# Cached attention values gathered by whole blocks and brought back through memory in every phase

## The diff under test

Values are gathered by whole blocks, 3 gathers of 8 KB rows for each list in place of 11 of 2 KB. Phase 0 no longer turns them on TensorE: in all phases they are stored to v_keys in 12 transfers and read back in four parts of 8 batches, each waited for on its own. The merged values of phase 0 are no longer waited for before its first scores. x1_T has a layout in which one store writes runs of 2 KB per partition and one load brings two query rounds in runs of 4 KB. The middle phases are written out instead of looped.

```diff
-        x1_T = dram("x1_T", [2, P, ROWS])
+        x1_T = dram("x1_T", [P, PAIRS_ALL, 2, 2 * P])
-        v_keys = dram("v_keys", [P, KEYS * HD])
+        v_keys = dram("v_keys", [P, RSP * ROW_G])
+        v_keys_by_slot = v_keys.rearrange("(b g) (u q e) -> u g b q e", g=G, u=3, q=4)
...
-        def phases(eng, do):
-            do(0, False, True)
-            with eng.Fori(1, PH - 1) as ph:
-                do(ph, True, True)
-            do(PH - 1, True, False)
+        def phases(do):
+            for ph in range(PH):
+                do(ph, ph > 0, ph < PH - 1)
...
@@ sync, query rounds
-                if on(0, PAIRS):
+                if on(0, PAIRS) and r % 2 == 0:
                     if on(4):
-                        sp.wait_ge(S["q_done"], r - 3)
+                        sp.wait_ge(S["q_done"], r - 2)
-                    sp.dma_start(x1q[s4], x1_T.rearrange("c p r -> p c r")[:, :, PAIR * r:PAIR * r + PAIR]
-                                 ).then_inc(S[f"x1_in{s4}"], 16)
+                    sp.dma_start(x1q_two[s4 // 2], x1_T[:, r:r + 2].rearrange("p i c r -> p (i c r)")).then_inc(S[f"x1_in{s4 // 2}"], 16)
...
@@ sync, phases
+            def store_values(ph, eng):
+                eng.wait_ge(S["v_merged_in"], 16 * 3 * (ph + 1))
+                for u in range(3):
+                    for g in range(G):
+                        eng.dma_start(v_keys_by_slot[u, g], v_raw[:, u, ROW_G * g:ROW_G * g + ROW_G]).then_inc(S["v_stored"], 16)
+            def load_values(part, lo, hi):
                 for m in range(lo, hi):
-                    n0 = 64 * half + 64 // VP * m
+                    n0 = 32 * part + 8 * m
                     for c in range(2):
+                        sp.dma_start(vK[0:KC, c, n0:n0 + 8, :], v_keys_by_key[c * KC:c * KC + KC, n0:n0 + 8, :]
+                                     ).then_inc(S[f"v_part{part}"], 16)
...
                 else:
+                    load_values(2, 0, 4)
+                    load_x1(ph, 0)
+                    load_values(3, 0, 4)
+                    load_x1(ph, 1)
                     sp.wait_ge(S["w3_clear"], 1)
                 load_w3(ph)
                 if more:
                     sp.wait_ge(S["s_done"], ph * PB + 25)
                     load_q(ph + 1, 0)
-                    sp.wait_ge(S["v_merged_in"], 16 * RS * (ph + 2))
-                    sp.dma_start(v_keys, v_raw).then_inc(S["v_stored"], 16)
-                    sp.wait_ge(S["v_stored"], 16 * (ph + 1))
+                    for part in (2, 3):
+                        sp.wait_ge(S[f"v_part{part}"], 16 * 8 * (ph + 1))
+                    store_values(ph + 1, sp)
+                    sp.wait_ge(S["v_stored"], 16 * 3 * G * (ph + 2))
                     load_values(0, 0, 2)
...
             load_q(0, 0)
+            store_values(0, sp)
+            sp.wait_ge(S["v_stored"], 16 * 3 * G)
+            load_values(0, 0, 4)
             load_q(0, 1)
-            phases(sp, phase)
+            load_values(1, 0, 4)
+            phases(phase)
@@ gpsimd
+            for u in range(3):
+                gather_keys(0, u)
+            for u in range(3):
+                gather_values(0, u)
             pool.wait_ge(S["k_orig_in"], 16 * 3)
-            pool.wait_ge(S["v_orig_in"], 16 * RS)
             pool.wait_ge(S["merged_k_out"], 16 * WS)
+            for u in range(3):
+                gather_keys(1, u)
+            pool.wait_ge(S["v_orig_in"], 16 * 3)
             pool.wait_ge(S["merged_v_out"], 16 * WS)
+            for u in range(3):
+                gather_values(1, u)
...
                         if b == 4:
-                            if later:
-                                pool.wait_ge(S["v_stored"], 16 * ph)
-                            else:
-                                pool.wait_ge(S["vtr_done"], 16)
-                        if b == 10:
-                            pool.wait_ge(S["v_orig_in"], 16 * RS * (ph + 2))
-                        if b == 19:
+                            pool.wait_ge(S["v_stored"], 16 * 3 * G * (ph + 1))
+                        if b == 11:
+                            pool.wait_ge(S["v_orig_in"], 16 * 3 * (ph + 2))
+                        if b == 14:
                             pool.wait_ge(S["k_orig_in"], 16 * 3 * (ph + 2))
-                        for n, v0, k0 in ((0, 4, 16), (1, 10, 19)):
-                            for i in range(2 * (b - v0), min(2 * (b - v0) + 2, RS)):
-                                if i >= 0:
-                                    gather(n, 3 + i)
+                        for n, v0, k0 in ((0, 4, 7), (1, 11, 14)):
+                            if 0 <= b - v0 < 3:
+                                gather_values(n, b - v0)
                             if 0 <= b - k0 < 3:
-                                gather(n, b - k0)
+                                gather_keys(n, b - k0)
@@ tensor
             def phase(ph, later, more):
-                if not later:
-                    pe.wait_ge(S["v_merged_in"], 16 * RS)
...
-                    if not later and step < len(VTR):
-                        for n in range(sum(VTR[:step]), sum(VTR[:step + 1])):
...
-                                last = nc.tensor.transpose(bank[2 + n % 3][0:KC, d * P:d * P + P],
-                                                           v_raw[:, c * KC * HD + dd:(c + 1) * KC * HD:HD], ident[:, :])
...
-                            if later and b % 16 == 0:
-                                pe.wait_ge(S[f"v_half{b // 16}"], 32 * VP * ph)
+                            if b % 8 == 0:
+                                pe.wait_ge(S[f"v_part{b // 8}"], 16 * 8 * (ph + 1))
```

More of the change, by code:

```diff
@@ L41 @@
 UROWS = PROWS // 2
+PAIRS_ALL = ROWS // (2 * P)
 OFFS = WINDOW + BLK - 2
@@ L116, in build @@
         eps_t = sb("eps_t", [P, 1])
-        slot_idx = sb("slot_idx", [P, PH, 2 * 3 + 2 * RSP], I32)
-        slot_now = sb("slot_now", [P, 2 * 3 + 2 * RSP], I32)
+        slot_idx = sb("slot_idx", [P, PH, 2 * 3], I32)
+        slot_now = sb("slot_now", [P, 2 * 3], I32)
         kv_col = sb("kv_col", [P, 8], I32)
@@ L123, in build @@
         idx_cols = sb("idx_cols", [P, 4], I32)
-        arena = sb("arena", [P, 25600])
+        arena = sb("arena", [P, 26112])
         rows_all = arena[:, 0:12288].rearrange("p (j e) -> p j e", j=WS)
@@ L132, in build @@
         k_raw = arena[:, 0:6144].rearrange("p (u g o d) -> p u g o d", u=3, g=G, o=BLK)
-        v_raw = arena[:, 6144:11776]
-        kT = arena[:, 11776:17408].rearrange("p (b k) -> p b k", b=PB)
-        vK = arena[:, 17408:25600].rearrange("p (c n d) -> p c n d", c=2, d=HD)
+        v_raw = arena[:, 6144:12288].rearrange("p (u e) -> p u e", u=3)
+        kT = arena[:, 12288:17920].rearrange("p (b k) -> p b k", b=PB)
+        vK = arena[:, 17920:26112].rearrange("p (c n d) -> p c n d", c=2, d=HD)
         ring = sb("ring", [P, 8032])
@@ L179, in build @@
         kv_bc_i = sb("kv_bc_i", [P, 2, B], I32)
-        r_int = sb("r_int", [P, 2 * RSP + 2 * G * RSP], I32)
+        r_int = sb("r_int", [P, 2 * RSP], I32)
         n_idx_bc = sb("n_idx_bc", [P, B], I32)
@@ L191, in build @@
         x1t = [cut(1536 + 512 * s, 512).rearrange("p (c r) -> p c r", c=2) for s in range(2)]
-        x1q = [cut(at, 512).rearrange("p (c r) -> p c r", c=2) for at in (0, 512, 1536, 2048)]
+        x1q_two = [cut(at, 1024) for at in (0, 1536)]
+        x1q = [t[:, 512 * i:512 * i + 512].rearrange("p (c r) -> p c r", c=2) for t in x1q_two for i in range(2)]
         sq = [cut(2560 + 512 * s, 512) for s in range(2)]
@@ L326, in a1 @@
                     sp.wait_ge(S["x1_ready"], r - 2)
-                    sp.dma_start(x1_T.rearrange("c p r -> p c r")[:, :, PAIR * here:PAIR * here + PAIR], x1t[here % 2]
-                                 ).then_inc(S[f"x1_out{here % 2}"], 16)
+                    sp.dma_start(x1_T[:, here], x1t[here % 2]).then_inc(S[f"x1_out{here % 2}"], 16)
                 if r == 2:
@@ L373, in load_x1 @@
             def load_x1(ph, half):
[L374 to L378, removed]
+                at = (ph * PROWS + half * UROWS) // PAIR
+                for c in range(2):
+                    sp.dma_start(xT_ph[:, c, half * UROWS:(half + 1) * UROWS].rearrange("p (i r) -> p i r", i=2),
+                                 x1_T[:, at:at + 2, c, :]).then_inc(S[f"x1_unit{half}"], 16)
+            def store_values(ph, eng):
[4 more added lines that the diff above has]
+            def load_values(part, lo, hi):
                 for m in range(lo, hi):
-                    n0 = 64 * half + 64 // VP * m
+                    n0 = 32 * part + 8 * m
                     for c in range(2):
-                        sp.dma_start(vK[0:KC, c, n0:n0 + 64 // VP, :], v_keys_by_key[c * KC:c * KC + KC, n0:n0 + 64 // VP, :]
-                                     ).then_inc(S[f"v_half{half}"], 16)
+                        sp.dma_start(vK[0:KC, c, n0:n0 + 8, :], v_keys_by_key[c * KC:c * KC + KC, n0:n0 + 8, :]
+                                     ).then_inc(S[f"v_part{part}"], 16)
```

(111 more changed lines are left out.)

22 lines of the change are left out of this document (3 added, 19 removed).

## The computation

```python
x = x + L0(x, idx0, weights0)                   # x is (B, T, D) = (128, 32, 256)
# L1: H=8 query heads, G=4 key heads, HD=32, BLOCK=16, WINDOW=128, 257 blocks per batch's table
q, k = rope(rms(x @ Wq.T)), rope(rms(x @ Wk.T)); v = x @ Wv.T
k_blocks = k_blocks.at[blk, :, off, :].set(k)   # blocks are (G, 16, 32): 8 KB each
v_blocks = v_blocks.at[blk, :, off, :].set(v)
k_all, v_all = k_blocks[block_tables], v_blocks[block_tables]
allowed = (kpos <= pos) & (kpos > pos - WINDOW) # at most 11 blocks of a batch can count
o = softmax(where(allowed, q @ k_all.T * SCALE, -inf)) @ v_all
x = x + o @ Wo.T
x = x + x @ W.T + adapter(x); x = x + L3(x, idx3, weights3) + bias
```

## Baseline

| what | us |
|---|---|
| median of 3 runs | 612.36 |
| lowest, highest | 608.15, 612.45 |
| the profiled execution | 612.01 |
| its span in the trace | 610.2 |

### Profiler output for the unedited kernel

One profiled execution on the slowest core, in us unless ns is written; L12 is line 12 of the kernel. 1 busy time (PEld: TensorE's weight loads), 2 busy tenths in 40 slices (PEclk: granted clock), 3 DMA queues, 4 the chain that ended last, 5 costly groups with the idle time before them and its releaser, 6 DMA issues.

```text
span 610.2 us, 12828 instructions
## 1 busy us (share of the span) xinstructions
PE 443.0 (73%) x3649; PEld 326.9 (54%) x3649; DVE 393.3 (64%) x1427; ACT 321.2 (53%) x953; POOL 258.5 (42%) x359
## 2 busy tenths in 40 slices
PE   0031799655366577576999977995997899987997
PEld 0021687544254355454675755673575576665675
DVE  6693499988469666457655756662656774867633
ACT  1210354215223466457585767683577686788661
POOL 4049176673758115785006785106685120312000
PEclk9985799878589697679999988999898999999999
DMA  4799866769988521254657288658169547142001
GB/s 127 91 268 390 311 211 191 188 216 397 415 309 303 188 75 49 55 151 147 225 89 182 64 195 229 240 90 176 42 162 239 223 123 159 16 88 64 2 27 43
DMA packets 125633, 103.13 MB, mean 169 GB/s; under 512 B 94179, under 2 KB 112339, under 8 KB 121592
## 3 DMA queue, kind: packets, MB, share of 16 engines
q1 hardware_dynamic: 105136, 48.92, 30.1%
q0 software_dynamic: 14480, 48.52, 23.7%
q10 hardware_dynamic: 5944, 4.84, 3.4%
HBM read 88.14 MB, written 39.14 MB: 209 GB/s over the span
## 4 chain that ended last, share of the span: by engine, by line
PE 40%; DVE 15%; DMA 14%; issue 13%; ACT 8%; POOL 5%; ACTq 2%; POOLq 2%; DVEq 0%; SPq 0%
PE bank L800 9%; PE bank L753 6%; PE bank L779 6%; DMA ring<-x_T 5%; PE bank L701 4%; PE bank L734 4%; PE bank L715 3%; DVE ring L996 2%; DVE ring L986 2%; ACTq L1236 2%; POOL arena L548 2%; ACT small L1402 2%; POOLq L573 2%; DMA x_T<-ring 2%; POOL ring L574 2%
## 5 line engine op out<-in xcount | busy, mean ns | idle before, releaser
L1385 ACT ACTIVATE ring<-ring 128x176 f32<-128x176 f32 x192 | 82.8, 432 | 93.2 <-DVE ring L1136 93.1
L574 POOL TENSOR_TENSOR ring<-mask_wide,cols 128x176 f32<-128x176 f32 x128 | 63.4, 499 | 127.4 <-DVE ring L1136 106.6
L1136 DVE CUSTOM_DVE_ANT_0 ring<-bank,ring 128x176 f32<-128x176 f32 x192 | 55.6, 337 | 79.5 <-PE bank L753 64.9
L1166 DVE TENSOR_SCALAR ring<-ring 128x176 f32<-128x176 f32 x256 | 81.8, 360 | 4.6
L779 PE MATMUL bank<-ident,ring 128*88 128x128 f32 x512 | 77.2, 293 | 3.3 <-DVE ring L1166 2.4
L779 PEld LDWEIGHTS bank<-ident,ring 128*88 128x88 f32 x512 | 55.5, 130 | 24.3 <-issue 14.4
L753 PE MATMUL bank<-arena,qT_ph 32*64 32x176 f32 x1024 | 57.7, 339 | 14.5 <-issue 7.1
L800 PE MATMUL bank<-ring,arena 88*64 88x128 f32 x512 | 36.9, 288 | 28.7 <-ACT small L1402 15.2
L548 POOL DMA_INDIRECT arena<-in_L_cond_v_blocks,slot_now x44 | 45.0, 1022 | 28.4 <-PE bank L765 17.0
L640 PE MATMUL bank<-wqkv,ring 128*128 128x256 f32 x128 | 34.8, 420 | 27.2 <-ACT ring L1279 27.2
L548 POOL DMA_INDIRECT arena<-merged_v,slot_now x44 | 45.9, 1043 | 17.9 <-issue 15.2
(11 more groups left out here) (221 smaller groups left out, 903.6 us busy)
## 6 DMA issues: line engine op xcount, KB each, us to landing
v_keys<-arena SPq DMA_DIRECT2D x3, 2816.0 KB, 10.7
arena<-v_keys SPq DMA_DIRECT2D x96, 88.0 KB
block_rows<-arena POOLq DMA_DIRECT2D x3, 2048.0 KB, 9.0
arena<-block_rows POOLq DMA_DIRECT2D x3, 2048.0 KB, 12.9
x_T<-ring SPq DMA_DIRECT2D x16, 256.0 KB, 2.2
ring<-x_T SPq DMA_DIRECT2D x16, 256.0 KB, 4.7
q_T<-ring SPq DMA_DIRECT2D x16, 256.0 KB, 6.2
qT_ph<-q_T SPq DMA_DIRECT2D x8, 512.0 KB, 4.6
```

The lines of the kernel that those rows point to most:

```text
L574: g.tensor_tensor(masks[b % 8], mask_wide[:, bass.ds(at, KEYS)], cols[:, 15:16].broadcast_to([P, KEYS]), op=ALU.add).then_inc(S["mask_read ...
L1136: v.tensor_tensor_reduce(out=shifted[b % 4][:, j, :], in0=bank[j][:, KEYS * i:KEYS * i + KEYS], in1=masks[b % 8], scale=-1.0, scalar=3.0e3 ...
L1166: v.tensor_scalar(normed[b % PR][:, j, :], probs[b % PR][:, j, :], p_inv[:, 2 * b + j:2 * b + j + 1], 1.0, ALU.mult, ALU.mult).then_inc(S[ ...
L1385: s_.activation(probs[b % PR][:, j, :], shifted[b % 4][:, j, :], ACT.Exp, scale=-1.0, bias=neg_max[:, 2 * b + j:2 * b + j + 1], accum_out= ...
```

## Expected

Bounds: one x1_T load in query rounds; in phase 0 the values' turning, then GpSimd's gathers; issue at the loop's turn. Savings of 15 (phase 0), 5 (phase 1), 5 (loop) and 6 (queries), together 31 us, gave 581 us, range 565 to 597.

## On the chip

Change in run time: -5.7%.

The changed kernel takes 578.26 us (median of 4 runs, 577.37 to 580.85) against 612.4 us for the kernel before in the same comparison. The ratio is 0.9433, with a 95% interval of 0.9386 to 0.948: some 34 us less.

A forecast was written before the change was run, and what follows sets the result against it.

The forecast's parts named there:

- Phase 0, said to be 15 us shorter: Phase 0: from 110 us to about 95, with the values' turning and the GpSimd stall gone.
- The arrival near the forecast: Start of phase 0: first values read back near 230 to 235 us, wanted at about 230, costing little.
- Phase 1, 5 us: Phase 1: about 5 us less, since its GpSimd pieces hardly stretched it.
- the loop's turn, 5 us: Turn of the middle phases' loop: 5 us less, from 4.40 us of issue in one piece, 6.5 with the next.
- The query rounds, 6 us: Query rounds, loads of x1_T: 6 us less, as longer runs get a larger share of busy DMA engines.
- the shallower prefetch, feared on the other side: Query rounds, in the slower case of 620 us: queries wait for a reload that is prefetched less deep.
- The feared contention: Phase 0, slower case: 128-byte pieces share DMA engines with next gathers, each part about 10 us late; 620 us in all.

## Review

### Why the prediction was right, and where its steps were not

**The outcome and its main cause.** The kernel went from 612.4 to 578.26 us, and 581 was predicted. The main cause is the gathering of values by whole blocks, which takes 16 of 28 gathers per phase off GpSimd's queue. With gathering by heads put back alone, at its old places and with its single store, the kernel took 598.92 us: 21 of the 34 us. Against a kernel with whole blocks at those same old places (571.08 us) it is 29 us by the ratios to the kernel before. A gather holds GpSimd for 1.01 us whether its rows have 2 KB or 8 KB. With gathers by heads two stand between masks and a mask comes every 3.0 us, so the two masks of a step come every 6.0 us, where an undisturbed step takes some 4.6 us. VectorE waited 25.9 us for masks in the kernel before (17.1 in phase 0, 8.6 in phase 1), 18.7 us with gathers by heads put back, and not at all in the changed kernel. The Trainium skill, in Perfetto Trace Analysis, section "What 'DMA-bound' means", has a related case, a kernel bound by the engine that issues its DMAs, whose track is solid with DMA slices; for it large descriptors are what matter. The trace agrees in part: GpSimd's timeline shows gathers of 1.01 us with 0.16 to 0.30 us between instructions, but with a mask behind every second one, and the loss was in the masks.

The steps of a phase show where the time went. A step is two batches; each phase of the trace is cut at its first use of values (TensorE's first probabilities times values) and eight steps later (us):

| phase | kernel | to the first use of values | next eight steps | rest |
|---|---|---|---|---|
| 0 | before | 21.8 | 51.4 | 36.9 |
| 0 | changed | 21.9 | 36.5 | 36.3 |
| 0 | gathers by heads put back | 13.0 | 50.9 | 36.7 |
| 1 | before | 12.4 | 42.6 | 41.0 |
| 1 | changed | 12.5 | 38.6 | 36.3 |
| 1 | gathers by heads put back | 12.1 | 43.5 | 36.6 |
| 2 | before | 17.1 | 37.8 | 36.7 |
| 2 | changed | 12.5 | 36.9 | 36.3 |
| 2 | gathers by heads put back | 12.0 | 43.7 | 36.5 |

**The whole, by what undoing each part gave back.** The third column is the difference of the ratios to the kernel before, times 612 us. The fourth is the difference to a kernel run on the same chip and as fast as the changed one (577.16 us; it has the turning's work added on other data).

| undone alone | time, us | by the ratios, us | on one chip, us |
|---|---|---|---|
| value gathers by whole blocks, with their places and 12 stores | 598.92 | 21 | 22 |
| middle phases written out | 587.45 | 8 | 10 |
| two query rounds per load, longer runs | 582.76 | 4 | 6 |
| sum | | 33 of 34.7 | 38 |

The sum does not say that nothing is left for the fourth part, values of phase 0 through memory in place of turned on TensorE, because the losses overlap. In phase 2 the loop put back alone costs 7.3 us and gathers by heads alone 6.5, yet the kernel before, with both, is only 5.8 us longer there than the changed one, and VectorE waits for no mask in it. A likely reason, not tried, is that GpSimd got ahead with its masks while the others stood at the loop's turn. In phase 0 the three single runs give 6.0, 2.9 and 2.1 us of the 15.4, so some 4 us there belong to no single undoing. The turning's work itself, put back on other data, cost nothing (577.16 us). The turning with GpSimd's wait behind it was never put back.

**Phase 0, said to be 15 us shorter: 15.4 (110.1 to 94.7), but by another path, so the agreement is partly luck.** The prediction counted about 10 us for no longer turning the values and held that values arriving near 230 to 235 us cost little, because the steps want them at about 230. They came at 235.44 us, but the steps wanted them at about 224, and TensorE stood 11.3 us. So the turning's time was turned into a wait of the same length: the first use comes 21.9 us into the phase, and came 21.8 us into it before. The arrival near the forecast has two errors in it that cancel: the stores began at 205.03 us and not at 209, and the first part's reading took 18.9 us (issued from 216.54 us on) and not 8 to 10. The whole gain lies in the eight steps behind the first use, 51.4 us before and 36.5 now, and with gathers by heads put back they take 50.9. The prediction left this pace about 5 of its 15 us. It also read the trace of the kernel before wrongly: probabilities times values start there at 240.18 us, not at 256.45, and the eight steps from there on are 6.4 us apart on the mean, not 12; the chain leaves out steps that were not on it.

What gathers by whole blocks bring to phase 0 is partly lost again before the first use of values. It comes 21.9 us into the phase in the changed kernel, 16.7 with whole blocks at the old places and 13.0 with gathers by heads and a single store.

**Phase 1, 5 us, and the loop's turn, 5 us: phases 1 and 2 together gave 14.5 (8.7 and 5.8).** The loop was put too small. In the kernel before, the end of phase 1 with the turn's 4.40 us in it is 4.7 us longer than in the changed kernel, and the first use of values in phase 2 comes 4.6 us later: together 9.3 us. With the loop put back the kernel took 587.45 us, 8 to 10 us more, most of it in phase 2 (7.3 us). The gathers' 5 us in phase 1 were right in kind and size: the eight steps took 42.6 us before and 38.6 now, and with gathers by heads put back the phase is 4.9 us longer. For phase 2 the prediction put the gathers at nothing, and in the kernel before that was so (37.8 us against 36.9). It holds only beside the loop: without the loop, gathers by heads cost phase 2 6.5 us.

**The query rounds, 6 us: 4.9.** The load that stood 27.62 us stands 20.23. With the old layout and one load per round the kernel took 582.76 us, the start of phase 0 moved back by 4.0 us, and the chain had loads of 28.47 and 11.75 us. Right in mechanism and about in size; the shallower prefetch, feared on the other side, cost nothing that shows.

**The feared contention is real and was paid inside the gain.** In the changed kernel the DMA engines are busy for 0.96 of the stretch from 222 to 235 us, yet move 251 GB/s, where the kernel before, with its gathers, moved 369 GB/s at the same share from 160 to 180 us (its row: the window in us, busy times, clock, DMA share, GB/s). The Trainium skill, in DMA: Bandwidth & Descriptors, section "Why small descriptors are slow (HBM only)", gives a fixed overhead per packet as one reason; the trace agrees with a rate that falls under 128-byte pieces, and does not separate its causes. The changed kernel puts the next phase's key gathers at 222.53 us, into this stretch. At the old places, from 235.53 us, the kernel took 571.08 us: values 5.4 us sooner, phase 0 90.4 us long. The intervals of the two ratios just touch (0.9228 to 0.9386, and 0.9386 to 0.948). Bringing only the first quarter of the values early shortened phase 0 by 3.0 us (572.0 us in all), since TensorE then stood 9.7 us for the second quarter.

```profile
160.00:180.00 20.00, 11.52 (x43) 8.68 (x41) 10.47 (x21) 4.58 (x11) 11.47 (x13) 0.70 0.96 369
```

**What stays open.** What the turning with GpSimd's wait behind it cost as a whole. Why the loop put back also lengthened phase 0 by 2.9 us. How the 21 us split between the gathers' hold on GpSimd and the packets' size: the waits for masks, 18.7 us, speak for the first. How much of the late first use of values is due to 12 stores in place of one was not tried alone.

### What to carry to other kernels

On a queue that both issues gathers and does small work that others wait for, count the time between two pieces of that work against the pace of the consumers: here a mask every 3.0 us against a batch every 2.3 us was the largest loss of all, and it shows as a slower pace rather than as one long wait. Work taken off an engine is worth only what is not filled by the wait for its replacement, so find when the replacement's data arrive, and when they are first wanted, before counting it. When gathers become few, place them anew: early is not better if it meets a transfer that is wanted sooner. Losses undone one at a time do not add up where one hides behind the other, as the gathers did behind the loop's turn in phase 2; compare them phase by phase.

### What the runs showed of the hardware

The time of a gather on GpSimd did not depend on its rows' size: the median was 1.01 us for 128 rows of 2 KB and 1.00 to 1.02 us for 128 rows of 8 KB, with single ones up to 1.32 and 1.37 us. At the loop's turn an engine stood with nothing to wait for that the profile shows: TensorE for 5.00 us in the kernel before, 4.40 of them on the chain that ended last, and 2.10 us more after two matmuls; VectorE for 5.51 us with the loop put back, while TensorE went on to its first scores there. Straight code showed 0.67 us on the chain in the same place. Issuing one read of values took SyncE from 0.54 to 7.23 us of the chain between 217 and 251 us in the changed kernel; the longest stood where the DMA engines' busy share was 1.04. Work that nothing needs kept TensorE's clock at its upper level: with the turning's work added the granted clock was 1.00 (2.4 GHz) from 224 to 236.6 us, and without it 0.63 on the mean of 222 to 235 us, part of it at 1.2 GHz, where TensorE was busy for 2.14 us of 13. In the next 21 us the two were alike (0.84 and 0.83), and the kernel was no faster for it.
